# Local attention layers over 24 sequences in one loop, feed-forward by sequence, one scaled maximum for a pair of heads

**Profile.** One profiled execution on the slowest core, in us unless ns is written; L12 is line 12 of the kernel. 1 busy time (PEld: TensorE's weight loads), 2 busy tenths in 40 slices (PEclk: granted clock), 3 DMA queues, 4 the chain that ended last, 5 costly groups with the idle time before them and its releaser, 6 DMA issues. The chain is left out here.

```text
span 4006.7 us, 52931 instructions
## 1 busy us (share of the span) xinstructions
PE 3174.5 (79%) x18875; PEld 1880.5 (47%) x18875; DVE 2277.9 (57%) x5890; ACT 2099.5 (52%) x4438; POOL 398.5 (10%) x318
## 2 busy tenths in 40 slices
PE   6999999998866677777777777777758888288888
PEld 4666666665443244343443443434423333056665
DVE  3666666664333475775766757657646664733332
ACT  3545545453344366566674666656726665143333
POOL 1010100000000111220211202212111110000000
PEclk9999999998877798998998999999979998677788
DMA  2000000000000000000000000000011110000000
GB/s 60 13 7 9 11 9 13 7 7 9 29 17 9 28 1 17 12 17 6 7 17 12 1 22 7 17 14 1 1 29 30 26 26 7 25 3 3 3 1 27
DMA packets 41579, 55.48 MB, mean 14 GB/s; under 512 B 6652, under 2 KB 35080, under 8 KB 40424
## 3 DMA queue, kind: packets, MB, share of 16 engines
q1 hardware_dynamic: 41032, 51.64, 4.9%
q10 hardware_dynamic: 288, 0.46, 0.1%
HBM read 41.41 MB, written 0.52 MB: 10 GB/s over the span
## 5 line engine op out<-in xcount | busy, mean ns | idle before, releaser
L2391 ACT ACTIVATE shared<-shared 128x128 f32<-128x128 f32 (+1 forms) x768 | 381.8, 500 | 186.8 <-DVE shared L2232 184.6
L2227 DVE CUSTOM_DVE_ANT_0 shared<-psum,const 128x128 f32<-128x128 f32 (+1 forms) x768 | 204.3, 303 | 261.7 <-PE psum L2011 245.3
L2019 PE MATMUL psum<-ident,shared 128*128 128x128 f32 x1152 | 216.2, 299 | 164.9 <-DVE shared L2242 164.9
L845 ACT ACTIVATE shared<-psum 128x512 f32<-128x512 f32 (+1 forms) x256 | 139.9, 546 | 369.8 <-PE psum L656 369.8
L742 DVE CUSTOM_DVE_ANT_0 shared<-psum,shared 128x1024 f32<-128x1024 f32 (+1 forms) x256 | 243.3, 988 | 130.2 <-PE psum L636 128.3
L1380 DVE TENSOR_REDUCE shared<-psum 128x1 f32<-128x1024 f32 (+1 forms) x256 | 243.6, 986 | 102.5 <-PE psum L1231 98.7
L1473 ACT ACTIVATE shared<-psum 128x512 f32<-128x512 f32 (+1 forms) x448 | 228.5, 568 | 98.8 <-PE psum L1242 98.4
L1961 PE MATMUL psum<-shared 128*128 128x512 f32 x384 | 222.2, 708 | 66.2 <-DVE shared L2193 59.9
L2400 ACT ACTIVATE shared<-psum 128x384 f32<-128x384 f32 x384 | 186.1, 485 | 164.7 <-PE psum L2019 164.0
L1900 POOL TENSOR_TENSOR shared<-shared,minus_half 128x16 f32<-128x16 f32 x48 | 139.0, 2895 | 1253.3 <-DVE shared L2210 1253.3
L636 PE MATMUL psum<-shared 64*128 64x512 f32 (+1 forms) x1024 | 253.0, 532 | 12.6 <-DVE shared L735 11.7
(11 more groups left out here) (323 smaller groups left out, 6507.1 us busy)
## 6 DMA issues: line engine op xcount, KB each, us to landing
shared<-in_lqkv SPq DMA_DIRECT2D x6, 1536.0 KB, 6.5
shared<-shared SPq DMA_DIRECT2D x366, 25.0 KB
shared<-in_w SPq DMA_DIRECT2D x32, 193.0 KB, 2.4
shared<-in_mask_i SPq DMA_DIRECT2D x4, 800.5 KB, 4.1
shared<-in_ctx SPq DMA_DIRECT2D x4, 768.0 KB
shared<-in_lwo SPq DMA_DIRECT2D x6, 512.0 KB, 4.1
shared<-in_w1e SPq DMA_DIRECT2D x18, 129.0 KB, 2.1
shared<-in_w2e SPq DMA_DIRECT2D x18, 128.0 KB, 2.2
```

The costliest lines, as they stand in the source:

```text
L2019: out = pe.transpose(k.bank(2 + h % 2)[:, c * P:(c + 1) * P], k.l_probs[:, h % 8, c * P:(c + 1) * P], k.ident[:])
L2227: out = dve.tensor_tensor_reduce(k.l_masked[:, h % 4, c:c + w], k.bank(h % 2)[:, c:c + w], k.const[:, BAND + c:BAND + c + w], 1.0, LOWEST, ...
L2391: out = act.activation(k.l_probs[:, h % 8, o:o + w], k.l_masked[:, h % 4, c:c + w], ACT.Exp, bias=k.l_nmax[:, h % 4, t:t + 1], scale=k.l_r ...
```

**Timings so far.**

| what | us |
|---|---|
| time, median of 3 runs (3996.07 to 4012.3) | 3998.32 |
| the profiled execution's own time | 4008.53 |
| its span | 4006.7 |
| TensorE (PE) busy in the span | 3174.5 |
| VectorE (DVE) busy | 2277.9 |
| ScalarE (ACT) busy | 2099.5 |
| exponentials, L2391, 768 of them | 381.8 |
| maxima, L2227, 768 of them, busy | 204.3 |
| the same, VectorE idle ahead of them | 261.7 |

**Reference program.**

```python
DEPTH = 6; HEADS = 16; DIM_HEAD = 64; WINDOW = 32; INNER = 1024; DIM_INNER = 341

def attn_layer(x, Wqkv, qs, ksc, Wo):
    q, k, v = (sh(t) for t in jnp.split(x @ Wqkv, 3, -1))
    q, k = l2norm(q) * qs, l2norm(k) * ksc
    q = q * cos * scale + rotate_half(q) * sin * scale
    k = k * cos * inv + rotate_half(k) * sin * inv
    out = local_attention(q, k, v)      # a query sees the 32 keys before it, and itself
    return out.transpose(0, 2, 1, 3).reshape(b, n, INNER) @ Wo

def ffn_layer(x, g, bln, W1, b1, W2, b2):
    xn = layernorm(x) * g + bln
    a, gate = jnp.split(xn @ W1 + b1, 2, -1)
    return a * jax.nn.gelu(gate, approximate=False) @ W2 + b2
...
for each layer:
    x = x + attn_layer(shift_tokens(x), ...)
    x = x + ffn_layer(shift_tokens(x), ...)
```

**Patch.** The loops over layers and sequences become one loop over 24 sequences (384 heads), with all counters running through. A step of the loop on sequence N prepares the next sequence, also across a layer's end, projects sequence N-1 and runs the feed-forward of N-2, in 256 columns and in bank 3 (and a part of bank 6). All transposed probabilities pass through bank 2. VectorE masks both heads of a pair in a row, and one instruction scales both pairs of maxima. The weights of queries and keys are loaded apart from those of the values. The diff is cut; functions whose only change is the numbering are left out, and of the loops the old lines, which stand in the kernel above.

```diff
@@ -1873,14 +1874,18 @@
 def l1f_sync(sp, k):
     sp.wait_ge(k.res, RES["l1f"])
     for i in range(0, DEPTH):
+        w = k.d.lqkv[bass.ds(i * P, P), :]
         sp.wait_ge(k.l_tab, i + FREE)
         sp.dma_start(k.l_scales[:], k.d.lscales[bass.ds(i, 1), :].to_broadcast([P, 2 * LD])).then_inc(k.l_scales_ld, 16)
+        if i:
+            sp.wait_ge(k.l_qk_psum, 4 * NB * i)
+        sp.dma_start(k.wqkv[:, 0:2 * INNER], w[:, 0:2 * INNER]).then_inc(k.l_qkv_ld, 16)
         sp.wait_ge(k.l_v_psum, 2 * NB * i + FREE)
-        sp.dma_start(k.wqkv[:], k.d.lqkv[bass.ds(i * P, P), :]).then_inc(k.l_qkv_ld, 16)
+        sp.dma_start(k.wqkv[:, 2 * INNER:3 * INNER], w[:, 2 * INNER:3 * INNER]).then_inc(k.l_vw_ld, 16)
         sp.wait_ge(k.l_y_psum, NB * i + FREE)
         sp.dma_start(k.l_wo[:], k.d.lwo[bass.ds(i * INNER, INNER), :].rearrange("(c p) d -> p c d", p=P))\
           .then_inc(k.l_wo_ld, 16)
-        sp.wait_ge(k.l_fres, 2 * i + FREE)
+        sp.wait_ge(k.l_fres, NB * i + FREE)
...
+    def qk(n, t, x):
+        b = 2 * n + t
+        if t == 0 and x == 0:
+            pe.wait_ge(k.l_xs, n + 1)
+            pe.wait_ge(k.l_v, 2 * n + FREE)
+            pe.wait_ge(k.l_qkv_ld, 16 * (n // NB + 1))
+        elif x == 0:
+            pe.wait_ge(k.l_v, 2 * n + 1 + FREE)
+            if n >= 2:
+                pe.wait_ge(k.l_res, n - 1 + FREE)
+            if n >= 3:
+                pe.wait_ge(k.l_gelu, 3 * (n - 2))
+        else:
...
+    def out_projection(n):
+        pe.wait_ge(k.l_wo_ld, 16 * (n // NB + 1))
+        pe.wait_ge(k.l_v, min(2 * (n + 2) + 1, 2 * NS) + FREE)
+        pe.wait_ge(k.l_oT_ready, (n + 1) * (LH // 2) + FREE)
...
+    def probs_T(n, h):
+        H = n * LH + h
+        pe.wait_ge(k.l_norm, H // 2 + 1 + FREE)
+        pe.wait_ge(k.l_pT, H + FREE)
+        for c in range(3):
+            out = pe.transpose(k.bank(2)[:, c * P:(c + 1) * P], k.l_probs[:, h % 8, c * P:(c + 1) * P], k.ident[:])
+        out.then_inc(k.l_pT_psum, 1)
...
+    def mean(n):
+        pe.wait_ge(k.l_fxs, n + 1)
+        pe.wait_ge(k.l_fres, n + FREE)
+        pe.matmul(k.bank(3)[:, 0:S], k.mean_w[:], k.xs[:, columns_of(n)], start=True, stop=True).then_inc(k.ln_mean, 1)
...
+    def gates(n):
+        pe.wait_ge(k.ln_done, LN["layers"] + n + 1 + FREE)
+        pe.wait_ge(k.l_f_ld, 64 * (n // NB + 1))
+        gate(n, 0, k.bank(3)[:, 0:S])
+        gate(n, 1, k.bank(3)[:, S:2 * S]).then_inc(k.l_f_psum, 1)
+        pe.wait_ge(k.l_v, min(2 * (n + 3) + 1, 2 * NS) + FREE)
+        gate(n, 2, k.bank(6)[:, 0:S]).then_inc(k.l_f_psum, 1)
+
+    def hidden(n, ms):
+        if 0 in ms:
+            pe.wait_ge(k.l_gelu, 3 * n + 2)
+        else:
+            pe.wait_ge(k.l_hT, 3 * n + 2 + FREE)
+        for m in ms:
+            c, w = FCH[m]
+            out = pe.matmul(k.bank(3)[0:w, m % 2 * S:(m % 2 + 1) * S], k.l_w1[:, c:c + w], k.xs[:, columns_of(n)],
+                            start=True, stop=True)
+        out.then_inc(k.l_f_psum, 1)
...
+    for step in range(HEADS + 2 * LH):
+        N, h = divmod(step, LH)
+        if N < NS and h % 2 == 0:
+            scores(N, h)
+        if 2 <= N:
             if h == 0:
+                mean(N - 2)
+            if h == 2:
+                var(N - 2)
+        if step % 2 == 0 and 6 <= step < HEADS + 6:
+            output(*divmod(step - 6, LH))
+        if 4 <= step < HEADS + 4:
+            probs_T(*divmod(step - 4, LH))
+        if 1 <= N <= NS and h == 6:
+            out_projection(N - 1)
+        if 2 <= N:
+            if h == 6:
+                gates(N - 2)
+            if h == 8:
+                hidden(N - 2, (0, 1))
+            if h == 10:
+                hidden(N - 2, (2,))
+            if h == 12:
+                hidden_out(N - 2)
+        if N < NS - 1:
+            if h in (0, 2):
+                qk(N + 1, 0, h // 2)
+            if h == 4:
+                values(N + 1, 0)
+            if h in (4, 5):
+                transposes(N + 1, 0, 0, h - 4)
+            if h in (8, 10):
+                qk(N + 1, 1, h // 2 - 4)
+            if h in (8, 9):
+                transposes(N + 1, 0, 1, h - 8)
+            if h == 12:
+                values(N + 1, 1)
+            if h in (13, 14):
+                transposes(N + 1, 1, 0, h - 13)
+            if h == 15:
+                transposes(N + 1, 1, 1, 0)
+                transposes(N + 1, 1, 1, 1)
 
 
...
-        def masked_max(n, h):
-            H = i * (NB * LH) + (n * LH + h)
...
+    def masked_max(n, h):
+        H = n * LH + h
+        if h == 0:
+            dve.wait_ge(k.l_rn, 4 * (n + 1) + FREE)
+        dve.wait_ge(k.l_s_psum, H + 1)
+        dve.wait_ge(k.l_exp, H - 3 + FREE)
+        for c, w, t in ((0, K0, 0), (K0, K1, 1)):
+            out = dve.tensor_tensor_reduce(k.l_masked[:, h % 4, c:c + w], k.bank(h % 2)[:, c:c + w],
+                                           k.const[:, BAND + c:BAND + c + w], 1.0, LOWEST, ALU.add, ALU.max,
+                                           k.l_max[:, h % 4, t:t + 1])
+        out.then_inc(k.l_taken, 1)
+
+    def largest(n, h):
+        s = slice(h % 4, h % 4 + 2)
+        dve.wait_ge(k.l_taken, n * LH + h + 2 + FREE)
+        dve.scalar_tensor_tensor(k.l_nmax[:, s, :], k.l_max[:, s, :], -1.0,
+                                 k.l_rnq[:, n % 2, :, h:h + 2].rearrange("p t h -> p h t"),
+                                 ALU.mult, ALU.mult).then_inc(k.l_max_ready, 1)
...
+    for step in range(HEADS + 2 * LH):
+        N, h = divmod(step, LH)
+        if N < NS and h % 2 == 0:
+            masked_max(N, h)
+            masked_max(N, h + 1)
+            largest(N, h)
+        if step % 2 == 0 and 2 <= step < HEADS + 2:
+            divided(*divmod(step - 2, LH))
+        if 2 <= N:
             if h == 0:
+                centred(N - 2)
+            if h == 3:
+                scaled(N - 2)
+            if h == 9:
+                hidden(N - 2, 0)
+                hidden(N - 2, 1)
+            if h == 11:
+                hidden(N - 2, 2)
+            if h == 13:
+                hidden_out(N - 2)
+        if N < NS - 1:
+            if h in (1, 3):
+                rotated(N + 1, 0, h // 3)
+            if h in (2, 4):
+                sums(N + 1, 0, h // 4)
+            if h == 7:
+                keys(N + 1, 0)
+            if h in (9, 11):
+                rotated(N + 1, 1, h // 11)
+            if h in (10, 12):
+                sums(N + 1, 1, h // 12)
+            if h == 13 and N % NB == NB - 2 and N // NB + 1 < DEPTH:
+                tables(N // NB + 1)
+            if h == 15:
+                keys(N + 1, 1)
+            if h == 14 and N < NS - 2:
+                shifted(N + 2)
+        if 1 <= N <= NS:
+            if h == 7:
+                residual(N - 1)
+            if h == 12:
+                shifted_sequence(N - 1)
+    dve.wait_ge(k.l_fres, NS + FREE)
     dve.tensor_tensor(k.xT[:], k.xT[:], k.rT[:], ALU.add).then_inc(k.res, 1)
 
...
+    def exps(n, h):
+        H = n * LH + h
+        act.wait_ge(k.l_max_ready, H // 2 + 1)
...
+    def copy_probs(n, h):
+        H = n * LH + h
+        act.wait_ge(k.l_pT_psum, H + 1 + FREE)
+        act.wait_ge(k.l_pv, H // 2 - 1 + FREE)
+        act.activation(k.l_pTs[:, h % 4], k.bank(2)[:, 0:3 * P].rearrange("p (c q) -> p c q", q=P), ACT.Copy)\
...
+    def gates(n):
+        act.wait_ge(k.l_f_ld, 64 * (n // NB + 1))
+        for m, (_, w) in enumerate(FCH):
+            act.wait_ge(k.l_f_psum, 4 * n + 1 + m // 2)
+            bank = k.bank(3)[:, m * S:(m + 1) * S] if m < 2 else k.bank(6)[:, 0:S]
+            act.activation(k.l_gate[m][0:w, :], bank[0:w, :], ACT.Gelu, bias=k.l_cols[0:w, 5 + m:6 + m])\
+               .then_inc(k.l_gelu, 1)
...
+    for step in range(HEADS + 2 * LH):
+        N, h = divmod(step, LH)
+        if step % 2 == 1 and 7 <= step < HEADS + 7:
+            outputs(*divmod(step - 7, LH))
+        if 2 <= N:
+            if h == 3:
+                log(N - 2)
+                rstd(N - 2)
+            if h == 7:
+                gates(N - 2)
+        if 4 <= step < HEADS + 4:
+            copy_probs(*divmod(step - 4, LH))
+        if N < NS:
...
-        k.l_gate = [k.cen[:, 1, :], k.sq[:, 0, :]]
-        k.l_hid = [k.sq[:, 1, :], k.lnv[:, 1, :], k.rstd[:, 1, :]]
+        k.l_gate = [k.cen[:, 1, 0:S], k.cen[:, 1, S:2 * S], k.sq[:, 1, 0:S]]
+        k.l_hid = [k.lnv[:, 1, 0:S], k.lnv[:, 1, S:2 * S], k.rstd[:, 1, 0:S]]
```

More of the change, by code:

```diff
@@ L141 @@
 AFF["layers"] = AFF["l1n"] + 5 * NB
-AFF["l3r"] = AFF["layers"] + 2 * DEPTH
+AFF["l3r"] = AFF["layers"] + NS
 AFF["l3n"] = AFF["l3r"] + 2
@@ L1894, in l1f_gpsimd @@
     pool.memset(k.xs_n[:], 0.0).then_inc(k.l_zeros, 1)
[L1896 to L1911, removed]
+    half = k.minus_half[:, 0:1].to_broadcast([P, LH])
+    for n in range(0, NS):
+        for t in range(2):
+            pool.wait_ge(k.l_ss_ready, 4 * n + 2 * t + 2)
+            pool.tensor_tensor(k.l_rnk[:], k.l_ss[:, t, 1], half, ALU.pow).then_inc(k.l_rn, 1)
```

(216 more changed lines are left out.)

540 lines of the change are left out of this document (55 added, 485 removed).

**Effect.** Change in run time: +0.27%.

| | before | after |
|---|---|---|
| time, median of 20 runs | 4000.05 us (3989.32 to 4015.55) | 4013.10 us (4000.46 to 4022.3) |
| ratio after to before | | 1.0027, 95% interval 1.0018 to 1.0036 |
| span of the profiled execution | 4006.7 us | 4009.4 us |
| first to last scores of the six layers | 1378.6 to 2900.1 us | 1377.4 to 2897.1 us |
| table loads that the trace shows between 1380 and 2945 us | 71 | 94 |

The time is the same within 0.3%, a hair slower. The joins are gone, and the six layers take as long as with them. First the busy windows of the kernel after (us and instructions of each engine, TensorE's clock); the first three answer to the earlier trace rows.

A forecast was written before the change was run, and what follows sets the result against it. No engine was taken as full; order and latency set a sequence's time. 24 x 54.5 us plus a tail of 40 gives 1348 in place of 1558, 210 less: 3998 - 210 = 3788; predicted 3780 us, range 3690 to 3870.

The forecast's parts named there:

- The joins: Between local attention layers: 52 us each without attention; the pipeline removes five, 260 us, and shortens the last one little.
- the price of the feed-forward inside a sequence: In each of 24 attention sequences: with the feed-forward beside attention, a sequence grows from 52 to 54.5 us.
- sums of work: Per sequence with the feed-forward: some 44 us on TensorE, 41 on VectorE, 40 on ScalarE.
- The feed-forward's own work: Per sequence: 5 to 6 us on TensorE, 3 on VectorE, and on ScalarE 2.4 plus four table loads of 1.28.
- a tail of 40 us: Behind the 24 sequences of the six layers: 40 us added to 24 x 54.5, giving 1348 us.
- TensorE's work: In each sequence: some 44 us, over 80% busy, in a strict order with the other engines.
- Table loads: ScalarE, feed-forward: four loads of 1.28 us in each sequence; a layer goes from twelve loads to sixteen.
- The pair mask: VectorE, attention: one scaled maximum per pair saves 1.3 us a sequence; a first exponential waits for two heads' maxima.
- The rival: Table loads and feed-forward chain, sharing banks 5 and 6 with projection, stall all engines: 65 us a sequence, about 4040; slower 0.04.

**Why the prediction was wrong.**

The forecast was 3780 us, in a range of 3690 to 3870; 4013.10 was measured, against 4000.05 before.

- **The main cause.** The feed-forward was moved into every sequence of attention, and there it costs about as much as the joins did: the changed kernel with the feed-forward left out took 3740 us, 273 less, 11.4 for each of 24 sequences. It stalls three engines that hand work to each other in fixed orders, and does not fill their idle time. A sequence with it took 65.2 us, without it 54.7, and the first two sequences of the changed kernel, which have none beside them yet, took 52.2 and 54.9. Between the first and the last scores five gaps of 57 us shrank to 10, some 235 us, and the sequences grew by some 233.
- **The step that failed** is the price of the feed-forward inside a sequence, in the prediction's words "I expect a sequence to grow from 52 to 54.5 us". It took sums of work of 44, 41 and 40 us for TensorE, VectorE and ScalarE to mean that there was room. The sums were nearly right for the last two (42.6 and 42.6 us in a sequence of 65). The feed-forward's own work was sized right too: against the run without it TensorE had 5.0 us more in a sequence, VectorE 3.3 and ScalarE 7.5. But the sequence became 10.5 us longer, more than the work that any one engine got, and TensorE also stood 5.4 us longer. The 54.5 would have been right for attention alone, which took 54.7.
- **Where the 10.5 us lie.** The step with the layer norm, between the scores of heads 4 and 6, has 3.8 of them (10.3 to 14.1 us) and the step with the Gelu 2.5 (6.0 to 8.5); the rest, 4.2 net, is spread over the other six.
- **The joins** were sized right, 52 us without a mask, 57 between scores, and are gone. The sum took 24 full sequences and a tail of 40 us. From the first scores at 1377.4 to the last residual at 2949 are 1572 us: two sequences without a feed-forward in 107, 21 in 65.2 each, and 96 for the last one and the tail. So 24 x 65 and 40 would have been 28 us too long, 23 of them for the first two sequences.
- **TensorE's work** was forecast as 44 us for each sequence and was 48.3, and part of that is the clock: 0.89 as the mean of a sequence. It was at its lower level (0.50) for some 6 us at the start of a sequence, behind 6 us in which TensorE had worked 2.5, and for some 7 us after the 4.3 us in which TensorE stood for the layer norm. The kernel before had 0.90 to 1.00 in a layer's first three sequences (0.87 in the very first). Even without the feed-forward the matmuls of a sequence took 43.3 us at 0.88, against 40.8 on average in the old second and third sequences and 39.1 in their best, at 1.00. What the clock alone cost was not measured.
- **Table loads** were priced as 5 us of ScalarE's slack. They are no slack: with squares in the place of logarithm and Gelu, which needs no load, the changed kernel took 97 us less, 1.0 us for each of 96 loads, and the kernel before 83 us less. The Trainium skill, "ScalarE: Activation LUTs", section "What ACT_TABLE_LOAD costs", has 1283 ns for the load, as this trace, and another 1380 ns of drain; the trace does not show that here, as the logarithm starts 1.29 us after the start of its load. Its section "Table sets: the hidden batching unit" counts one load for a logarithm and then an exponential, in a set that holds both; here each had its own (24 and 24). Whether one set would save the second was not tried.
- **Order inside one step** is a part of the price. ScalarE's logarithm and exponential stood ahead of the copy that TensorE waited for; moving them behind it, with the same work, gave 54 us back (3959). The 14.1 us step became 9.9, but the next one rose from 7.1 to 8.6, and of the 4.2 us a sequence kept 2.4.
- **The pair mask** was counted as 1.3 us less of VectorE and a small delay. Alone in the kernel before it cost 53 us. In the pipeline it was the other way round: with single masks put back the kernel took 4068 us, 54 more, in sequences at a clock of 0.80 in place of 0.89. The sign depends on the schedule around it; in the changed kernel the pair mask helped, so it is no cause of the missing gain.
- **The rival** that was named for a slower time had the right number and the wrong chance: 65 us for a sequence, with 0.04 on a slower kernel, and 0.02 on one within 0.5%, which came. Its 4040 us were high by the first two sequences. Its mechanism, loads and the layer norm's chain, is borne out in part, by the 97 us for the loads and the 54 for the order. It also named the sharing of banks 5 and 6 with the projection; the changed kernel puts the feed-forward in bank 3 and a part of bank 6, and what sharing bank 6 costs was not tried. The one bank for the transposed probabilities did not matter without the feed-forward, where a second one moved the time by 2 us; with the feed-forward in place it was not tried.

Still open: loads and order account for at most 97 and 54 of the 273 us (they overlap, and were not taken out together). The rest, at least 122 us, is of the size of what the feed-forward adds to TensorE's busy time, some 5 us in each of 24 sequences, but no run separated it.

**What to carry to other kernels.**

Idle time that is spread over a tightly coupled chain is no room for more work: before counting on it, look at which queue stands ahead of which in the step where the work is put, and price it as serial unless the trace shows an engine that others don't wait for. A long operation of ScalarE (a table load, or two) goes behind the copies that TensorE waits for in the same step. A change with two parts should be measured part by part, as a part that loses in one schedule can win in the other.

**What the runs showed that was not expected.**

- A table load costs the kernel 1.0 us of its 1.28 in the pipeline. In the kernel before it is 1.15 us on average: 1.4 for each of the eight of a layer that stood beside attention, and under 1 for those in the join. So the loads that looked hidden beside attention cost more than those without attention beside them.
- One instruction less for each pair and a wait for two heads in place of one is worth +53 us in the old order and -54 us in the new one, where most of the difference goes with the granted clock, 0.89 against 0.80.
- The granted clock fell in the new order even without the feed-forward: 0.87 to 0.90 in each sequence from the second on, against 0.91 to 1.00 in the second and third sequences of the old layers. The Trainium skill, "TensorE: Matmul & The Clock Gate", section "What's actually happening", has the gate set by how busy the engine was recently. The trace agrees in two places: the clock went down to 0.50 behind 6 us in which TensorE worked 2.5, and behind 4.3 us in which it did not work, and was 1.00 in the 37 us in which it worked 28.3.
